# Selective scans that take rows of B by DMA, and a local attention whose tick is issued in quarters, in an eight-layer network on eight cores

**Profiler page.** The page is one execution under the profiler, slowest core; times in us unless marked ns, Lnnn a source line. Parts: engine busy times, 40 slices in busy tenths (PEclk is TensorE's granted clock), DMA queues, the critical chain, the costliest instruction groups (busy, mean ns, idle before and its releaser), DMA issues. The chain is left out here.

```text
span 4970.8 us, 83035 instructions; the slowest of 8 cores (4944.6 to 4970.8 us)
## 1 busy us (share of the span) xinstructions
PE 3786.7 (76%) x30084; PEld 2197.4 (44%) x30084; DVE 2979.8 (60%) x4628; ACT 2414.1 (49%) x4964; POOL 2348.9 (47%) x2277
## 2 busy tenths in 40 slices
PE   5577777768998549857687787786877778688777
PEld 2122223322332236523465565464655656455555
DVE  5888872558886664455664664663646556266643
ACT  4555553146665126510465555564655555311655
POOL 0599970006773117503464464562736546122633
PEclk8688898885556769968788888897988888777877
DMA  1000000000000000030222122121221212100000
GB/s 39 0 0 1 0 1 22 9 3 0 1 0 2 3 19 1 27 118 9 70 79 92 43 76 82 45 90 58 85 85 59 81 58 65 62 1 1 23 19 3
DMA packets 88087, 178.16 MB, mean 36 GB/s; under 512 B 17767, under 2 KB 34351, under 8 KB 85506
## 3 DMA queue, kind: packets, MB, share of 16 engines
q1 hardware_dynamic: 86722, 169.71, 10.7%
q0 software_dynamic: 960, 3.15, 0.2%
HBM read 122.47 MB, written 50.33 MB: 35 GB/s over the span
## 5 line engine op out<-in xcount | busy, mean ns | idle before, releaser
L462 PE MATMUL L_attn_Y<-L_attn_hC,ident 128*128 128x512 f32 x768 | 579.0, 856 | 79.0 <-POOL L_attn_hC L552 77.3
L3066 POOL TENSOR_TENSOR L_ffn_l_t<-L_ffn_l_t 128x512 f32<-128x512 f32 x328 | 424.1, 1293 | 156.6 <-DVE L_ffn_l_t L3098 156.6
L2859 PE MATMUL L_ffn_l_A<-L_ffn_w_high,L_ffn_h_high 128*128 128x512 f32 x496 | 270.8, 546 | 144.1 <-DVE L_ffn_l_t L3098 78.6
L486 ACT ACTIVATE L_attn_dA<-L_attn_dt,L_attn_A 128x512 f32<-128x512 f32 x384 | 265.3, 691 | 211.8 <-DVE L_attn_h L630 206.7
L3072 POOL TENSOR_TENSOR L_ffn_l_t<-L_ffn_l_t,L_ffn_l_rn 128x512 f32<-128x512 f32 x328 | 342.0, 1043 | 49.0 <-POOL L_ffn_l_rn L3068 0.9
L545 POOL TENSOR_TENSOR L_attn_dBx<-L_attn_dtx,L_attn_BS 128x512 f32<-128x512 f32 x256 | 322.0, 1286 | 0.1
L462 PEld LDWEIGHTS L_attn_Y<-L_attn_hC,ident 128*128 128x128 f32 x768 | 152.9, 242 | 315.7 <-POOL L_attn_hC L552 160.9
L3124 DVE TENSOR_TENSOR x_window<-x_window,L_ffn_l_A 128x128 f32<-128x128 f32 (+3 forms) x80 | 21.5, 269 | 450.7 <-PE L_ffn_l_A L2936 450.7
L630 DVE TENSOR_TENSOR_SCAN L_attn_h<-L_attn_dA,L_attn_h,L_attn_dBx 128x512 f32<-128x512 f32 x192 | 241.6, 1278 | 46.4 <-ACT L_attn_dA L486 25.2
L2880 PE MATMUL L_ffn_l_T<-ident,L_ffn_l_t 128*128 128x128 f32 x1312 | 219.1, 293 | 66.0 <-POOL L_ffn_l_t L3072 64.7
L630 DVE TENSOR_TENSOR_SCAN L_attn_h<-L_attn_dA,L_attn_dBx 128x512 f32<-128x512 f32 x192 | 233.0, 1220 | 58.5 <-issue 34.0
(11 more groups left out here) (441 smaller groups left out, 10094.7 us busy)
## 6 DMA issues: line engine op xcount, KB each, us to landing
L_ffn_l_vs<-L_ffn_vd SPq DMA_DIRECT2D x552, 128.0 KB
L_ffn_vd<-L_ffn_l_vn SPq DMA_DIRECT2D x64, 512.0 KB, 2.8
w_L_ffn_wqkv<-in_L_ffn_wqkv SPq DMA_DIRECT2D x6, 1536.0 KB, 6.7
w_L_ffn_wo<-in_L_ffn_wo SPq DMA_DIRECT2D x6, 512.0 KB, 7.0
w_L_ffn_tabs<-in_L_ffn_tabs SPq DMA_DIRECT2D x6, 512.0 KB, 7.8
w_L_ffn_w<-in_L_ffn_w SPq DMA_DIRECT2D x8, 384.0 KB, 3.0
L_ffn_vd<-L_ffn_l_vn SPq DMA_DIRECT2D x8, 384.0 KB, 3.0
x<-in_xT SPq DMA_DIRECT2D x1, 2048.0 KB, 9.0
```

The costliest lines, as they stand in the source:

```text
L462: nc.tensor.matmul(Y[o][:, half(s)], chip.ident[:, :], hC[:, k % HC, :], start=state(s) == 0, stop=state(s) == NS - 1).then_inc(Y_ps, 1)
L486: nc.scalar.activation(dA[k % DA][:, :], dt[:, o, span(s)], ACT.Exp, scale=A[:, o, state(s):state(s) + 1]).then_inc(dA_in, 1)
L2859: mm = nc.tensor.matmul(out, h[:, b, tokens], w[:, columns], start=i == 0, stop=i == 2)
L3066: nc.gpsimd.tensor_tensor(here, here, t2[:, g % 2, :, :, :], ALU.add).then_inc(sum_in, 1)
```

**Timings so far.**

| what | value |
|---|---|
| time before, median of 3 runs | 5037.36 us (5037.07 to 5042.89) |
| time of the profiled execution | 4972.67 us |
| its span, slowest core | 4970.8 us |
| spans of the cores | 4944.6 to 4970.8 us |
| mean granted TensorE clock of the cores | 0.793 to 0.803 of full speed |
| PE, DVE, ACT, POOL busy | 76%, 60%, 49%, 47% of the span |
| steps of the first scan | about 200 to 711 us of the span |
| steps of the second scan | about 1174 to 1551 us |
| the six layers of local attention with their MLPs | about 2402 to 4275 us |

**Task.**

```python
dA  = jnp.exp(dt[..., None] * A)
dBx = dt[..., None] * Bc[:, :, None, :] * xc[..., None]
# second scan: B_tilde = where(|A| < 1e-8, dt, (dA - 1) / (A + 1e-10)); dBx = B_tilde * Bc * xc
h = dA_t * h + dBx_t                      # along the tokens
y = jnp.einsum('bdn,bn->bd', h, C_t)
```

```python
q, k, v = heads(shift_tokens(x) @ Wqkv)
q, k = rotary(l2norm(q) * qs), rotary(l2norm(k) * ksc)
sim = jnp.where(mask, -big, einsum(q, k of own and previous window) * 8)
x = softmax(sim) @ v @ Wo + x
```

**Modification.** In both scans the rows of B are no longer spread by TensorE. The 16 rows are written to DRAM once, and the sync engine's queue spreads each by a broadcasting DMA into one of three buffers of 128 x 1024 (512 KB), two steps' worth, each as soon as the row three back has been used. The matmul for B and, in the first scan, ScalarE's copy of it go away; the PSUM bank that comes free is a third dA in the first scan. In the first scan VectorE takes the second block's product with C in every third step. In the second scan the product with B goes to GpSimd; the sum that gives B_tilde goes to VectorE, where it takes dt times a flag along, so that ScalarE's operation for that goes away.

In the local attention every engine walks a tick in four quarters, each with one of the tick's groups and a fixed share of the rest. The scores come after the first group, the projections of V go to the second and third quarter, and the output projection and its addition are done one tick later, in the third quarter. GpSimd adds the halves of a group before it finishes the norm of the group before. The buffer hb has one place instead of two.

```diff
+            BR, B_ROWS = 3, BATCH * N_STATE
+            Brows = nc.dram_tensor(f"{tag}_Brows", (N_STATE, TOK), F32, kind="Internal").ap()
+            Bs = sbuf(mid, nc, f"{tag}_Bs", [P, BR, SEQ])
+            rows_out = chip.sem(f"{tag}_rows_out")
+            B_in = [chip.sem(f"{tag}_B_in{i}") for i in range(BR)]
+
+            def spread_row(sp, m):
+                b, n = m // N_STATE, m % N_STATE
+                row = Brows[n:n + 1, b * SEQ:(b + 1) * SEQ].broadcast_to([P, SEQ])
+                sp.dma_start(Bs[:, m % BR, :], row).then_inc(B_in[m % BR], 16)
...
+                    for c in range(NCHUNK):
+                        sp.wait_ge(dbl_in, c + 1)
+                        sp.dma_start(Brows[:, chunk(c)], dbl[0:N_STATE, chunk(c)]).then_inc(rows_out, 16)
+                    sp.wait_ge(rows_out, 16 * NCHUNK)
+                    for m in range(BR):
+                        spread_row(sp, m)
...
-                DA, DBX, HC, NB, SPLIT_AHEAD = (2, 4, 4, 1, 8) if from_conv else (3, 3, 3, 2, 8)
+                DA, DBX, HC, NC, SPLIT_AHEAD = (3, 4, 4, 1, 8) if from_conv else (3, 3, 3, 1, 8)
...
-                Bb = [psum(ctx, nc, f"{tag}_Bb{i}", [P, CH]) for i in range(NB)]
-                Cb = psum(ctx, nc, f"{tag}_Cb", [P, CH])
+                Cb = [psum(ctx, nc, f"{tag}_Cb{i}", [P, CH]) for i in range(NC)]
...
                     dtx = sbuf(ctx, nc, f"{tag}_dtx", [P, 2, nblk, SEQ])
-                    BS, CS = [sbuf(ctx, nc, f"{tag}_{n}", [P, 2, CH]) for n in ("BS", "CS")]
+                    CS = sbuf(ctx, nc, f"{tag}_CS", [P, 2, CH])
                 else:
-                    quo, flat_dt, Bt = [sbuf(ctx, nc, f"{tag}_{n}", [P, 2, CH]) for n in ("quo", "flat_dt", "Bt")]
-                    uB = sbuf(ctx, nc, f"{tag}_uB", [P, 3, CH])
+                    quo = [psum(ctx, nc, f"{tag}_quo{i}", [P, CH]) for i in range(2)]
+                    Bt, uB = [sbuf(ctx, nc, f"{tag}_{n}", [P, 3, CH]) for n in ("Bt", "uB")]
...
-                on_pool = lambda o: from_conv and o == nblk - 1
+                POOL_SKIPS = 3
+                on_pool = lambda s, o: from_conv and o == nblk - 1 and s % POOL_SKIPS < POOL_SKIPS - 1
+                by_pool = lambda s: s - s // POOL_SKIPS if from_conv else 0
+                by_dve = lambda s: s * nblk - by_pool(s)
+                B_row = lambda s: Bs[:, s // HALVES % BR, half(s)]
...
+                @block.sync
+                def _(sp):
+                    for m in range(BR, B_ROWS):
+                        sp.wait_ge(dBx_in if from_conv else uB_in, (m - BR + 1) * HALVES * nblk)
+                        spread_row(sp, m)
+
...
+                        if on_pool(s, o):
+                            pe.wait_ge(hC_p, by_pool(s + 1))
+                        else:
+                            pe.wait_ge(hC_d, by_dve(s) + o + 1)
...
                     pe.wait_ge(pick_in, 1)
-                    spread_B(0)
-                    spread_B(1)
                     for s in range(STEPS + 1):
-                        if s + 2 < STEPS:
-                            spread_B(s + 2)
                         if s < STEPS:
                             spread_C(s)
...
-                    def keep_B(s):
-                        act.wait_ge(B_ps, s + 1)
-                        need(act, dBx_in, (s - 1) * nblk)
-                        nc.scalar.activation(BS[:, s % 2, :], Bb[s % NB][:, :], ACT.Copy).then_inc(BS_in, 1)
-
...
                         n = state(s)
                         need(act, Bt_in, s - 1)
-                        nc.scalar.activation(flat_dt[:, s % 2, :], dt[:, 0, span(s)], ACT.Copy, scale=flat[:, n:n + 1]).then_inc(flat_in, 1)
                         act.wait_ge(dA_in, s + 1)
-                        nc.scalar.activation(quo[:, s % 2, :], dA[s % DA][:, :], ACT.Identity,
+                        nc.scalar.activation(quo[s % 2][:, :], dA[s % DA][:, :], ACT.Identity,
                                              scale=invk[:, n:n + 1], bias=ninvk[:, n:n + 1]).then_inc(quo_in, 1)
...
-                            keep_C(s)
+                            if on_pool(s, nblk - 1):
+                                keep_C(s)
                             for o in range(nblk):
                                 if s + 1 < STEPS:
                                     decay(s + 1, o)
-                                if o == 0 and s + 2 < STEPS:
-                                    keep_B(s + 2)
...
-                        nc.gpsimd.tensor_tensor(dBx[:, k % DBX, :], dtx[:, s // PER % 2, o, half(s)], BS[:, s % 2, :], ALU.mult).then_inc(dBx_in, 1)
+                        nc.gpsimd.tensor_tensor(dBx[:, k % DBX, :], dtx[:, s // PER % 2, o, half(s)], B_row(s), ALU.mult).then_inc(dBx_in, 1)
...
-                    def factor(s):
-                        pool.wait_ge(flat_in, s + 1)
-                        pool.wait_ge(quo_in, s + 1)
-                        need(pool, dBx_in, s - 1)
-                        nc.gpsimd.tensor_tensor(Bt[:, s % 2, :], flat_dt[:, s % 2, :], quo[:, s % 2, :], ALU.add).then_inc(Bt_in, 1)
+                        nc.gpsimd.tensor_tensor(hC[:, k % HC, :], h[:, s % 2, o, :], CS[:, by_pool(s) % 2, :], ALU.mult).then_inc(hC_p, 1)
+
+                    def gated_input(s):
+                        wait_for_B(pool, s)
+                        need(pool, dBx_in, s - 2)
+                        nc.gpsimd.tensor_tensor(uB[:, s % 3, :], xc[:, 0, span(s)], B_row(s), ALU.mult).then_inc(uB_in, 1)
...
-                            weigh(s, nblk - 1)
+                            if on_pool(s, nblk - 1):
+                                weigh(s, nblk - 1)
                             if b + 1 < BATCH and r % 4 == 0 and 4 <= r < 4 + 4 * nblk * HALVES:
                                 i = r // 4 - 1
                                 scaled_input(b + 1, i // HALVES, i % HALVES)
                         else:
-                            if s + 2 < STEPS:
-                                factor(s + 2)
                             if s + 1 < STEPS:
                                 product(s + 1)
+                            if s + 2 < STEPS:
+                                gated_input(s + 2)
...
+                    def factor(s):
+                        n = state(s)
+                        dve.wait_ge(quo_in, s + 1)
                         need(dve, dBx_in, s - 2)
-                        nc.vector.tensor_tensor(uB[:, s % 3, :], xc[:, 0, span(s)], Bb[s % NB][:, :], ALU.mult).then_inc(uB_in, 1)
+                        nc.vector.scalar_tensor_tensor(Bt[:, s % 3, :], dt[:, 0, span(s)], flat[:, n:n + 1], quo[s % 2][:, :],
+                                                       ALU.mult, ALU.add).then_inc(Bt_in, 1)
...
                     for s in range(STEPS):
                         for o in range(nblk):
                             scan(s, o)
                         if not from_conv and s + 2 < STEPS:
-                            gated_input(s + 2)
+                            factor(s + 2)
                         for o in range(nblk):
-                            if not on_pool(o):
+                            if not on_pool(s, o):
                                 weigh(s, o)
...
-    for n in range(-AHEAD, NU + 1):
-        through_T += [("p", n - 1, i) for i in range(2) if 1 <= n <= NU]
-        for g in groups_at(n + AHEAD):
-            through_A.append(("g", g))
-            through_T += [("g", g - LAG)] * (g >= LAG)
-        if n + AHEAD == NU - 1:
-            through_T += [("g", g) for g in range(len(groups) - LAG, len(groups))]
+    for n in range(-AHEAD, NU + 2):
+        for k in range(QUARTERS):
+            for g in share_of(groups_at(n + AHEAD), k):
+                through_A.append(("g", g))
+                through_T += [("g", g - LAG)] * (g >= LAG)
+            if k == QUARTERS - 1 and n + AHEAD == NU - 1:
+                through_T += [("g", g) for g in range(len(groups) - LAG, len(groups))]
+            through_T += [("p", n - 1, i) for i in range(2) if k == 1 and 1 <= n <= NU]
+            through_A += [("v", u, part) for u in values_at(n + 1) for part in range(PARTS) if k == 1 + part]
+            through_A += [("o", n - 2)] * (k == 2 and 2 <= n)
         through_T += [("o", n - 1, i) for i in range(2) if 1 <= n <= NU]
-        through_A += [("v", u, part) for u in values_at(n + 1) for part in range(PARTS)]
-        through_A += [("o", n - 1)] * (1 <= n <= NU)
...
-            for n in range(-AHEAD, NU + 1):
-                if 0 <= n < NU:
-                    scores(n)
-                if n >= 1:
-                    turn_weights(n - 1)
-                for k, g in enumerate(groups_at(n + AHEAD)):
-                    project(g)
-                    if g >= LAG:
-                        turn_group(g - LAG)
-                    if k == 1 and n >= 1:
+            for n in range(-AHEAD, NU + 2):
+                for k in range(QUARTERS):
+                    for g in share_of(groups_at(n + AHEAD), k):
+                        project(g)
```

(168 more changed lines are left out.)

65 lines of the change are left out of this document (29 added, 36 removed).

**Estimate beforehand.** The prediction took TensorE to bound the second scan, GpSimd the first, and VectorE's wait for the output projection to couple the attention's engines. Savings of 45 + 40 + 80 = 165 us took 5037 to 4870 us, range 4770 to 4970.

**Outcome.** Run time went down by 4.8%.

The changed kernel took 4764.64 us (median of 10 runs, 4753.33 to 4802.2) beside 5035.56 us for the kernel before (10 runs, 4977.72 to 5075.69). The ratio is 0.952, 95% interval 0.948 to 0.956: 4.8% faster, or 4796 us on the 5037.36 us that the prediction started from. It leaves out executions in which the cores of a die show a lower granted clock and take longer, so it is not the quotient of the two medians. The direction was right, and the gain of 241 us was larger than the 167 us forecast.

What follows compares the result with a forecast made beforehand.

Steps and rivals of the forecast that it cites:

- the term too small: Second scan: with the matmul for B gone, TensorE still bounds it, saving 45 us over 128 steps.
- at the same clock: Second scan: TensorE's granted clock stays 0.50, so a step falls from 3.17 to about 2.8 us.
- the 3.7 allowed: First scan: a step falls from 4.0 to 3.7 us, saving 40 us in 128 steps.
- the 0.2 us that the prediction added to 3.5: First scan: GpSimd and VectorE land near 3.5 us a step; non-overlapping work makes it 3.7.
- some 1400: Local attention: the total time in us from which a 6% gain, 80 us, was taken.
- TensorE's idle time is all that can be had: Local attention: TensorE's own work is unchanged, so at most its idle 15% can be gained.
- the forecast share of 6%: Local attention: the expected gain, 80 us of some 1400 us.
- the projection one tick later and scores behind a group: Local attention: together these remove most of the engine coupling from VectorE's 436 us wait at 80 tick ends.
- The way to the other side: First scan at half clock costs 98 us more, attention gains nothing: kernel takes 5090 us; chance of slower 0.07.
- the three terms: Savings forecast for second scan, first scan and local attention: 45 + 40 + 80 = 165 us.

**Why the prediction was right in its direction and too small in its sum.**

**The main cause.** The kernel got 216 us of stage time shorter in three stages that do not touch each other: with the two scans changed and the attention left alone, both scans kept their whole gain (119 us) and the attention stayed at 1634 us. The local attention gave 97 us (1636 to 1538 us), because the output projection was moved one tick later: with that move alone, in the old order, the six layers took 1507 us, 127 us less. The rest of what the change does to the tick took 31 us of that back. The second scan gave 69 us (404 to 335 us), because TensorE at half clock bounded it and lost one matmul, 0.79 us in its record, a step: with a matmul of that shape put back the scan took 402 us. The first scan gave 50 us (510 to 460 us), because GpSimd bounded it and gave a third of one product to VectorE: with the product back on GpSimd it took 508 us.

**Second scan: the right limit, the term too small.** The prediction took TensorE as the limit, with 2.7 us of matmuls left in a step, and expected 2.8 us a step at the same clock, 45 us saved. The step came to 334.8 / 128 = 2.62 us, 69 us saved. The part of the reasoning that failed was "at the same clock". Where TensorE was at its lower level, its matmuls of a step did take 2.73 us, which would have been 349 us for the scan; but with less to do it was granted 0.71 on average instead of 0.50 throughout, made up its arrears at the higher level, and VectorE, busy 289 of 300 us, took over as the limit. Of the 24 us by which the term was too small, some 14 us are the clock and some 10 us the margin between 2.73 and 2.8 us. The same matmul put back brought the clock down to 0.51 and the time to 402 us. The scan before is a stretch in which the trace shows TensorE busy 326 of 330 us and still granted only its lower level, 1.2 GHz. The Trainium skill, "TensorE: Matmul & The Clock Gate", Part 1, "What's actually happening", says that the gate follows how busy TensorE has been recently and that half rate is what it falls back to. The trace does not agree, and the measurement decides: the busier scan had the lower clock (294 of 300 us at 0.51 with the matmul put back, 242 of 300 us at 0.72 without it). Why is open.

**First scan: right, and slightly too small.** The prediction expected a step of 3.7 us after GpSimd, the limit, gave away a third of a product. GpSimd's limit, the 0.43 us a step taken from it and the hiding of the B rows all came as forecast: with that product back on GpSimd, and the other parts of the change kept, 48 of the 50 us were gone. A step took 460.1 / 128 = 3.59 us instead of the 3.7 allowed, so 50 us were saved and not 40; of the 0.2 us that the prediction added to 3.5 for work that does not overlap, half was needed. The rows of B landed in 3.7 us, well inside the 7.2 us of two steps, and GpSimd is charged with no wait for them.

**Local attention: right in the wait it named, wrong in two steps behind it.** The prediction named VectorE's wait for the output projection as what couples the engines, and that is shown: undoing the late projection alone, with everything else of the change kept, brought the attention from 1538 back to 1623 us. The first miss is the length: the six layers take 1636 us and not "some 1400". The second is where the gain comes from. The prediction held that TensorE's idle time is all that can be had. With the whole change its idle time hardly changed, its busy time did. TensorE in the six layers, core 5, in us, matmul records that overlap counted once:

| kernel | idle | busy | of it output projection | clock |
|---|---|---|---|---|
| before | 340 | 1288 | 186 | 0.85 |
| dealt tick, projection at its end | 366 | 1251 | 191 | 0.90 |
| after | 335 | 1198 | 161 | 0.92 |
| old order, projection late | 300 | 1207 | 154 | 0.90 |

A matmul's record is not bare work: the output projection issues the same 1280 matmuls in all four and takes 154 to 191 us. So a busy share of 85% did not say that only the other 15% could shrink. The Trainium skill, "Trainium Kernel Development and Optimization", "Performance Expectations", says that matmul busy time is a bad metric for how close a kernel is to the roofline, because matmuls are pipelined. This trace agrees in that the busy time of the same matmuls depends on the order around them. Nor is the clock the main cause of the gain: the second and the last row have the same 0.90 and lie 116 us apart in the stage. That the forecast share of 6% is also the measured one (97 of 1636 us) is luck: the prediction took it out of the idle time, and the 97 us are a gain of 127 us less a loss of 31 us that it did not expect. The Trainium skill, "PSUM — Partial Sum Buffer", "Engine vs sequencer instructions", says that the queues of VectorE, ScalarE and GpSimd are strictly first in, first out. The trace agrees: in a tick of the kernel before, the addition of the output stood 4.7 us for its matmuls, and the next scores were reduced only behind it. Over the six layers VectorE waited 620 us for output, scores and squares before, and 506 us with the late projection alone.

**The dealing in quarters was counted as help and costs 31 us.** The prediction had "the projection one tick later and scores behind a group" remove the coupling together. The scores behind a group are part of the dealing, in which every engine walks the tick in four quarters; the delayed norm and the single place of the buffer hb came with it. With the projection at the tick's end the dealt order is worth 10 us (1634 to 1623); with the projection late it loses 31 us (1507 to 1538). TensorE's idle time on core 5 is 35 us longer there (335 us, where the old order with the late projection has 300). Waits moved too: ScalarE waits 337 us for projections, where that order has 145, and VectorE 244 us for ScalarE's squares, where it has 78. But VectorE waits that much less for output and scores, and its sum is the same (507 and 506 us), so this chain is not shown to be the loss. The single place of the buffer hb is not it: in the changed kernel ScalarE waits 28 us in all for that buffer, with two places 42 us. With the norm finished at once the stage took 1529 us, some 10 us less. Which of the other moved parts (the scores, the values, the weights) costs the rest was not separated, and the cause stays open.

**The way to the other side** that the prediction thought strongest was TensorE falling to half clock in the first scan. It did not: the clock there was 0.88 before and 0.90 after. The sum of the three terms, 165 us, stands against 216 us of stage time; the 51 us between them are 24 of the second scan, 10 of the first and 17 of the attention. The ratio of the timed runs gives 241 us on 5037 us. The profiled executions differ by 211 us on core 5, and no trace shows where the timed runs spent the rest.

**What to carry to other kernels.**

Where an engine works through a fixed order, look for the one operation in it that waits for the end of a long chain, and move it behind work that is ready: this was worth 127 us by itself, with no work removed. Even dealing of everything else over the tick looked like the same idea and lost 31 us, so such moves are to be timed one by one. In a stage where TensorE sits at its lower clock level and is full, the clock may rise when a matmul is taken away: here a step got 0.54 us shorter, where at the same clock it would have got 0.42 us shorter (3.15 to 2.73 us), and the matmul's record was 0.79 us.

**What the runs showed of the hardware that was not expected.**

- TensorE stayed at 0.50 of full clock for the whole second scan while its records covered 99% of the time. With one 0.79 us matmul fewer in each 3.15 us step it was granted 0.71 on average; with the matmul put back, 0.51.
- Dealing the tick in quarters raised the clock in the attention from 0.85 to 0.90 and shortened the stage by only 10 us.
- A DMA that reads one 4 KB row of DRAM and writes it to 128 partitions, 512 KB in all, landed in 3.7 us (median; 3.4 to 11.0) while all eight cores ran the same program.
- The time of a scan repeats within 2 us over the eight cores and over kernels that leave it alone (459.4 to 461.0 us for the first), while the attention scatters by 9 to 52 us over the cores of one run.
